# A vision-transformer layer on one core: pairs 6 and 7 run alike, and the experts' part of all 16 images moves to the end

## The chip, the core and the metric
The kernel runs on 1 core of a Trainium2 chip. The time is device microseconds of one launch; before the change it is 110.4 us, the median of 3 runs (110.29 to 110.53). Below, TensorE is PE (its weight loads are PEld), VectorE is DVE, ScalarE is ACT, GpSimd is POOL and SyncE is SP. Engines run their own instruction lists in order and meet at semaphores.

## The reference, cut to what matters
16 images are cut into 64 patches of 768 numbers; a linear layer makes 192 features of each, and a class token is put in front, so each image has 65 tokens. Then one transformer layer:

```
h = concat(cls, patchify(x) @ W + b)                       # 16 x 65 x 192
h = h + attention(layernorm(h))                            # 12 heads of 16, causal, @ Wo + bo
z = layernorm(h); Xn = z / |z|                             # soft mixture of 8 experts, 4 slots each
logits = Xn @ slot directions                              # 65 x 32
D = softmax(logits over tokens); C = softmax(logits over the 32 slots)
X_slots = D^T Xn                                           # 32 x 192 per image
H = gelu(X_slots @ W_down + b_down)                        # 24 hidden units per expert
Y_slots = H @ W_up + b_up
h = h + C @ Y_slots
```

The causal mask makes the class token attend only to itself, so what it gives is the same for all images.

## The kernel before, in words
All arithmetic is float32 (masks and idle fillers are bfloat16). The 16 images are worked in 8 pairs of 2, 128 patch tokens on the 128 partitions; the class token runs once, beside the first pairs. Each engine's order is written out by hand. For pairs 1 to 5 a software pipeline is used: `slot(t)` holds attention of pair t, routing of pair t-1, the embedding of pair t+2 and the slot inputs of pair t-2. After slot 5 there is a hand-written tail, in which pair 7's attention, the routing of pairs 5, 6 and 7, and the experts' part are woven together.

The steps of a pair in attention: `scores`, `largest_scores` and `subtract_largest` (DVE), `exponentials` (ACT, L1185, in two parts: g 0 is one third of the heads, g 1 two thirds, into the tile `probs`), `turn_probs` (PE, L520, six 128x128 transposes), copies to `probs_t` (`turned_probs` on ACT; for pairs 6 and 7 the second copy is `turned_late_probs` on DVE, L1006), `context` (PE, L529), `normalise_context` (DVE, L953), `turn_context`, `projection`, `residual_and_mean`. There is one `probs` tile: the exponentials of pair p wait for pair p-1's transposes and for its `p_sum`, the first instruction of `normalise_context` (L1188, L1189).

The second normalisation is `residual_and_mean`, `variance`, a power on POOL (L352), `norm2` (DVE, L911), which writes `xn`; POOL then makes `xn_rel` from it. It has one set of small tiles, so the pairs follow one another. PE turns `xn` (`turn_norm2`), ACT copies it into `xn_t`, and PE makes the logits. Routing gives `disp` (weights over tokens) and `comb` (weights over slots); both are turned (`turn_weights`), and `slot_inputs` multiplies `disp` by `xn_rel`; the result goes into `slots_t`.

The experts' part: `hidden_units` (PE, L643, 32 small matmuls for 8 images, into `hid_bank`), Gelu on ACT (L1283, two activations for 8 images), `spread_hidden` (DVE, L1048), `slot_outputs(c)` (PE, L652, 4 images each, four passes over 192 columns), `slot_biases(c)` (DVE, L1057, gives `y_slots`), `token_outputs(p)` (PE, L662), `token_residual(p)` (DVE, L1061), and `cls_outputs(c)` (PE, L673), which adds up the class rows over the four c in one bank. Before the change this part runs in two halves. Images 0 to 7: their hidden units stand in PE's list between `context(7)` and `turn_context(7)`, and slot outputs 0 and 1, token outputs 0 to 3 and `cls_outputs(0)` fill PE's waits in the routing of pairs 6 and 7. Images 8 to 15 follow at the end.

Exp and Gelu need different tables in ACT. `load_table` (L1140) issues a tiny activation whose function makes the table load happen. In the tail it is called for Gelu, for Exp, and for Gelu again.

Outputs: SP stores pairs 0 to 3 when four residuals are ready, pairs 4 and 5 after six, pair 7 after eight, and then the class rows; ACT stores pair 6. SP's last instruction waits for its four stores.

Of the kernel before, what the change touches and what calls it, by code (L numbers as in the profile page):

```python
# [31 lines left out]

GROUPS = B // 4

EARLY_IMAGES = B // 2

# [24 lines left out]
def vit_tower_kernel(nc, xt, wtok, pack_a, pack_b, pack_d, pack_c, out_tok, out_cls):  # L61
    with ExitStack() as ctx:
# [63 lines left out]
        probs = sb("probs", [128, RG, KC, SC])  # L126
# [5 lines left out]
        ln2_bn = sb("ln2_bn", [128, 6])  # L132
        ln2_mv = sb("ln2_mv", [128, 2])
        ln2_s = sb("ln2_s", [128, 6])
        xn = [sb("xn_0", [128, D]), sb("xn_1", [128, D])]
        xn_rel = [sb("xn_rel_0", [128, D]), sb("xn_rel_1", [128, D])]
        xn_t = sb("xn_t", [DC, KC, 129])
# [11 lines left out]
        last_d_max = sb("last_d_max", [64, 1])  # L149
        last_d_exp = sb("last_d_exp", [64, 129])  # L150
        last_d_sum = sb("last_d_sum", [64, 1])
        last_d_inv = sb("last_d_inv", [64, 1])
        last_disp = sb("last_disp", [128, 128])
        last_disp_t = sb("last_disp_t", [128, 64])
# [48 lines left out]
        def logits_bank(p):  # L203
            return o_ps if p == PAIRS - 2 else q_ps
# [18 lines left out]
         probs_ready, pt_ready, psum_ready, pinv_ready, ctx_ready, ctxt_ready, h1_ready, ln2_step, xn_ready,  # L223
# [4 lines left out]
             "ctxt_ready", "h1_ready", "ln2_step", "xn_ready", "xrel_ready", "xnt_ready", "cmax_ready", "dmax_ready",  # L228
# [3 lines left out]
        late_pt_ready = sem("late_pt_ready")  # L232
        last_dmax_ready, last_dexp_ready, last_dinv_ready, last_disp_ready = (
            sem(n) for n in ("last_dmax_ready", "last_dexp_ready", "last_dinv_ready", "last_disp_ready"))
        (slot_logits_done, token_logits_done, disp_turned, comb_turned, last_dispt_ready, last_inputs_done,
         last_slots_ready) = (
            sem(n) for n in ("slot_logits_done", "token_logits_done", "disp_turned", "comb_turned", "last_dispt_ready",
                             "last_inputs_done", "last_slots_ready"))
# [6 lines left out]
        WAIT_INPUTS, WAIT_COPY = 15, 4  # L245
# [22 lines left out]
        def _(sp):  # L268
# [17 lines left out]
        def _(pool):  # L286
# [65 lines left out]
            def norm2_powers(p):  # L352
                power(ln2_s[:, 2:4], ln2_s[:, 0:2], powers[:, 1:3], ln2_step, LN2_STEPS * p + 3)
# [31 lines left out]
        def _(pe):  # L385
# [134 lines left out]
            def turn_probs(p):  # L520
                for g, groups in enumerate((range(0, 1), range(1, RG))):
                    pe.wait_ge(probs_ready, 2 * p + g + 1)
                    for r in groups:
                        for m in range(KC):
                            at = (r - groups.start) * 2 + m
                            last = tr(s_ps[:, g, at * 128:(at + 1) * 128], probs[:, r, m, 1:1 + 128], ident[:, :])  # L526
                    last.then_inc(pt_done, 1)
# [27 lines left out]
            def logits_by_token(p):  # L555
                pe.wait_ge(xnt_ready, p + 1)
                pe.wait_ge(q_ready, min(p + 3, PAIRS))
                has(pe, dexp_ready, p if p < PAIRS - 2 else PAIRS - 2)
# [4 lines left out]
                two_chunks(logits_bank(p)[:, 0:NS], lambda k: xn_t[:, k, 0:128], lambda k: slot_dirs[:, k, 0, :])  # L563

            def logits_by_slot(p):
                mm(logits_bank(p)[0:64, 64:64 + 129], ident_b[:, 0:64], slot_mask[:, :], start=True, stop=False)
                two_chunks(logits_bank(p)[0:64, 64:64 + 129],
                           lambda k: slot_dirs[:, k, :, :].rearrange("p b s -> p (b s)"),
                           lambda k: xn_t[:, k, :], first=False).then_inc(ll_done, 1)

            def last_slot_logits():
                pe.wait_ge(xnt_ready, PAIRS)
                pe.wait_ge(dexp_ready, PAIRS - 2)
                mm(q_ps[0:64, 0:129], ident_b[:, 0:64], slot_mask[:, :], start=True, stop=False)
                two_chunks(q_ps[0:64, 0:129], lambda k: slot_dirs[:, k, :, :].rearrange("p b s -> p (b s)"),
                           lambda k: xn_t[:, k, :], first=False).then_inc(slot_logits_done, 1)

            def last_token_logits():
                two_chunks(t_ps[:, 0:NS], lambda k: xn_t[:, k, 0:128], lambda k: slot_dirs[:, k, 0, :])\
                    .then_inc(token_logits_done, 1)  # L580

            def turn_last_disp():
                pe.wait_ge(last_disp_ready, 1)
                pe.wait_ge(h1_ready, PAIRS)
                tr(k_ps[:, 0:128], last_disp[:, :], ident[:, :]).then_inc(disp_turned, 1)

            def turn_last_comb():
                pe.wait_ge(comb_ready, PAIRS)
                pe.wait_ge(cexp_ready, PAIRS)
                tr(t_ps[:, 0:128], comb[:, :, :, :].rearrange("p c b s -> p (c b s)"), ident[:, :]).then_inc(comb_turned, 1)  # L590
# [18 lines left out]

            def last_slot_inputs():  # L610
                pe.wait_ge(last_dispt_ready, 1)
                pe.wait_ge(xrel_ready, PAIRS)
                for kc in range(KC):
                    last = mm(k_ps[0:DC, kc * 64:(kc + 1) * 64], xn_rel[(PAIRS - 1) % 2][:, kc * DC:(kc + 1) * DC],
                              last_disp_t[:, :], start=True, stop=True)
                last.then_inc(last_inputs_done, 1)
# [35 lines left out]
            def slot_outputs(c):  # L652
                if c >= 2:
                    pe.wait_ge(y_ready, c + 1)
# [7 lines left out]
            def token_outputs(p):  # L662
                pe.wait_ge(combt_ready, p + 1)
                pe.wait_ge(ys_ready, p // 2 + 1)
                if p == 0:
                    pe.wait_ge(dexp_ready, PAIRS - 1)
                if p == 4:
                    pe.wait_ge(combt_ready, PAIRS)
                half = slice(64 * (p % 2), 64 * (p % 2) + 64)
                mm(y_bank[p][:, 0:D], comb_t[half, p, :], y_slots[half, p // 2, :], start=True, stop=True)\  # L670
                    .then_inc(y_done, 1)

            def cls_outputs(c):  # L673
                pe.wait_ge(ys_ready, c + 1)
                if c == 0:
                    pe.wait_ge(y_ready, 1)
# [61 lines left out]
            logits_by_token(PAIRS - 2)  # L738
            logits_by_slot(PAIRS - 2)
            slot_outputs(0)  # L740
            turn_norm2(PAIRS - 1, t_ps)
            slot_outputs(1)
            last_slot_logits()
            last_token_logits()
            turn_weights(PAIRS - 2)
            turn_last_disp()
            token_outputs(0)
            token_outputs(1)
            last_slot_inputs()
            token_outputs(2)  # L750
            token_outputs(3)
            slot_inputs(PAIRS - 2)
            cls_outputs(0)
            turn_last_comb()
            pe.wait_ge(last_slots_ready, 1)
            pe.wait_ge(slots_ready, PAIRS - 1)
            hidden_units(range(EARLY_IMAGES, B))
            cls_outputs(1)
            slot_outputs(2)
            slot_outputs(3)  # L760
            for p in range(4, 6):
                token_outputs(p)
            for p in range(6, PAIRS):
                token_outputs(p)
            cls_outputs(2)
            cls_outputs(3)

        @block.vector
        def _(dve):
# [12 lines left out]
            dve.memset(last_disp[:, :], 0.0)  # L782
# [118 lines left out]
            def residual_and_mean(p, bank):  # L901
# [4 lines left out]
                norm2_mean(ln2_bn, ln2_mv, h_all[:, p, :], ln2_step, LN2_STEPS * p)  # L906

            def variance(p):
                norm2_variance(ln2_mv, ln2_s, ln2_step, LN2_STEPS * p)

            def norm2(p):  # L911
                norm2_factor(ln2_s, ln2_step, LN2_STEPS * p)
                dve.wait_ge(ln2_step, LN2_STEPS * (p + 1))
                has(dve, xnt_done, p - 1)
                has(dve, xrel_ready, p - 1)
                dve.tensor_scalar(xn[p % 2][:, :], h_all[:, p, :], ln2_mv[:, 0:1], ln2_s[:, 5:6], ALU.subtract, ALU.mult)\  # L916
# [18 lines left out]
            def largest_logits(p):  # L935
                dve.wait_ge(ll_done, p + 1)
                has(dve, dexp_ready, p)
                dve.tensor_reduce(c_max[:, :], logits_bank(p)[:, 0:NS], AX.X, ALU.max, negate=True).then_inc(cmax_ready, 1)
# [469 lines left out]
```

## Time and profile before

| | us |
|---|---|
| median of 3 runs | 110.4 |
| the profiled execution's own time | 110.4 |
| its span, first to last instruction | 108.7 |
| PE busy | 98.9 (91%) |
| DVE busy | 75.6 (70%) |
| ACT busy | 51.6 (47%) |
| POOL busy | 28.0 (26%) |

The time holds 1.7 us that lie outside the span. PE's clock was granted in full for the whole span. In a timeline row the first number is the start, the second the length, "x4" is the number of instructions merged in the row, and the bracket is the idle time of the engine just before it and what ended that. A matmul in float32 is issued as several passes, which the rows count singly.

### The profile page before, as it was taken

The page shows a single profiled execution, that of the slowest core. Times are in us where ns is not written, and L with a number is a line of the kernel's source. Part 1 is how long each engine was busy: PE and PEld are TensorE (multiplying, and loading weights), DVE is VectorE, ACT ScalarE, POOL GpSimd, SP SyncE. Part 2 cuts the span into 40 slices and gives each one's busy share as a digit, 9 for nine tenths or more (in the row PEclk, how much of TensorE's full clock was granted, in tenths as well). Part 3 has the DMA queues.
Part 4 walks back from the last instruction along what each step waited for, and adds up shares of the span by engine and source line. Part 5 has one row for each costly group of instructions (what it writes and reads, how often), then busy time and mean ns, then how long its engine had stood idle before and what let it go on. Part 6 is the DMA issues. An engine that isn't in the chain of part 4 may idle for free.

```text
span 108.7 us, 3169 instructions
## 1 busy us (share of the span) xinstructions
PE 98.9 (91%) x1186; PEld 85.2 (78%) x1186; DVE 75.6 (70%) x277; ACT 51.6 (47%) x161; POOL 28.0 (26%) x65
## 2 busy tenths in 40 slices
PE   5878689998999999999999999999999996898791
PEld 4557677997899699979989998999787874685470
DVE  6605726959985895688578759856977968767552
ACT  1300360750365537536823843585472467867500
POOL 5710475018144004402230332044022002420000
DMA  2999500022004000400130040000000000000204
GB/s 71 368 312 320 179 0 6 3 45 106 0 0 145 6 0 3 145 6 0 26 125 0 6 128 23 0 0 6 0 0 0 9 0 0 6 3 0 106 38 149
DMA packets 2751, 6.36 MB, mean 59 GB/s; under 512 B 320, under 2 KB 1232, under 8 KB 2736
## 3 DMA queue, kind: packets, MB, share of 16 engines
q1 hardware_dynamic: 2160, 5.47, 15.9%
q10 hardware_dynamic: 576, 0.69, 1.8%
q8 instruction: 9, 0.15, 0.6%
q14 instruction: 6, 0.05, 0.2%
HBM read 5.36 MB, written 0.80 MB: 57 GB/s over the span
## 4 chain that ended last, share of the span: by engine, by line
PE 65%; DVE 13%; DMA 7%; ACT 5%; issue 5%; ACTq 1%; POOL 1%; DVEq 0%; POOLq 0%
PE q_ps L395 12%; PE t_ps L470 11%; PE k_ps L395 7%; DMA pa<-pack_a 7%; PE o_ps L395 6%; PE k_ps L483 5%; PE s_ps L526 4%; PE o_ps L390 3%; DVE v_pairs L948 3%; PE s_ps L657 3%; PE w_ps L606 2%; DVE ctx_n L963 2%; PE w_ps L395 2%; PE t_ps L390 1%; DVE p_inv L960 1%
## 5 line engine op out<-in xcount | busy, mean ns | idle before, releaser
L340 POOL TENSOR_TENSOR ln_s<-ln_s,powers 128x2 f32<-128x2 f32 x8 | 5.7, 708 | 36.6 <-DVE ln_s L817 36.6
L470 PE MATMUL t_ps<-wt,xt_next 128*128 128x192 f32 x72 | 12.7, 326 | 0.0
L470 PEld LDWEIGHTS t_ps<-wt,xt_next 128*128 128x128 f32 x72 | 11.5, 190 | 0.0
L340 POOL TENSOR_TENSOR ln_rstd<-ln_rstd,powers 128x1 f32<-128x1 f32 x8 | 4.4, 554 | 18.9 <-DVE ln_rstd L927 18.9
L1190 ACT ACTIVATE probs<-s_sub 128x260 f32<-128x260 f32 (+1 forms) x16 | 8.3, 526 | 1.9 <-DVE s_sub L897 0.9
L921 DVE TENSOR_TENSOR h_all<-t_ps,pa 128x192 f32<-128x192 f32 x7 | 2.5, 358 | 9.0 <-DMA pa<-pack_a 4.6
L897 DVE TENSOR_TENSOR s_sub<-s_ps,s_max 128x260 f32<-128x260 f32 (+1 forms) x16 | 8.6, 554 | 0.1
L891 DVE TENSOR_REDUCE s_max<-s_ps 128x12 f32<-128x780 f32 x8 | 7.7, 964 | 1.1 <-PE s_ps L515 1.0
L395 PE MATMUL q_ps<-ln_t,pb 96*96 96x128 f32 (+1 forms) x64 | 8.5, 274 | 0.0
L395 PE MATMUL k_ps<-ln_t,pb 96*96 96x128 f32 (+1 forms) x64 | 8.3, 271 | 0.0
L1172 ACT ACTIVATE q_t<-q_ps 96x256 f32<-96x256 f32 x8 | 3.0, 381 | 11.0 <-PE q_ps L395 11.0
L483 PE MATMUL k_ps<-pb,ln_t 96*64 96x96 f32 x128 | 7.8, 252 | 0.3 <-ACT k_heads L1180 0.3
L395 PEld LDWEIGHTS q_ps<-ln_t,pb 96*96 96x96 f32 (+1 forms) x64 | 7.7, 163 | 0.3 <-issue 0.2
L1207 ACT ACTIVATE ctx_t<-o_ps 96x256 f32<-96x256 f32 x7 | 2.7, 379 | 10.2 <-PE o_ps L390 10.2
L395 PEld LDWEIGHTS k_ps<-ln_t,pb 96*96 96x96 f32 (+1 forms) x64 | 7.4, 162 | 0.0
L1180 ACT ACTIVATE k_heads<-k_ps,head_mask 96x256 f32<-96x256 f32 x16 | 6.7, 467 | 1.0 <-PE k_ps L395 1.0
L483 PEld LDWEIGHTS k_ps<-pb,ln_t 96*64 96x64 f32 x128 | 6.3, 136 | 1.0 <-ACT k_heads L1180 0.5
L1201 ACT ACTIVATE probs_t<-s_ps 128x256 f32<-128x256 f32 (+1 forms) x14 | 6.5, 470 | 0.8 <-PE s_ps L526 0.8
L526 PE MATMUL s_ps<-ident,probs 128*128 128x128 f32 x48 | 6.8, 274 | 0.1
L395 PE MATMUL o_ps<-pc,ctx_t 96*128 96x192 f32 x28 | 6.4, 352 | 0.3 <-ACT ctx_t L1207 0.3
L361 POOL TENSOR_TENSOR xn_rel<-xn,cls_xn 128x192 f32<-128x192 f32 x8 | 4.7, 592 | 6.9 <-DVE xn L916 6.9
L538 PE MATMUL o_ps<-v_pairs,probs_t 128*64 128x34 f32 x168 | 6.5, 223 | 0.0
(243 smaller groups left out, 231.9 us busy)
## 6 DMA issues: line engine op xcount, KB each, us to landing
xt_next<-xt SPq DMA_DIRECT2D x7, 384.0 KB, 3.0
pc<-pack_c SPq DMA_DIRECT2D x1, 769.0 KB, 8.9
wt<-wtok SPq DMA_DIRECT2D x2, 288.0 KB, 4.1
pb<-pack_b SPq DMA_DIRECT2D x1, 432.0 KB, 7.9
xt_first<-xt ACTq DMA_DIRECT2D x2, 192.0 KB, 4.3
out_tok<-h_all SPq DMA_DIRECT2D x1, 384.0 KB, 2.3
pa<-pack_a ACTq DMA_DIRECT2D x1, 194.5 KB, 7.6
pd<-pack_d SPq DMA_DIRECT2D x1, 192.0 KB, 7.7
```

What stands on the lines that cost most here:

```text
L340: pool.tensor_tensor(dst, src, exponents, ALU.pow).then_inc(step, 1)
L361: pool.tensor_tensor(xn_rel[p % 2][:, :], xn[p % 2][:, :], cls_xn[:, :], ALU.subtract).then_inc(xrel_ready, 1)
L395: last = mm(dst, lhs(kc), rhs(kc), start=first and kc == 0, stop=kc == KC - 1)
L470: last = mm(bank[:, 0:D], x[:, c, :], wt[:, c, :], start=c == 0, stop=c == PC - 1)
L483: last = mm(k_ps[64 * e:64 * e + 64, b * DC:(b + 1) * DC], ln1_t[p % 2][0:DC, k, 64 * b:64 * b + 64], heads, start=k == 0, stop=k == KC - ...
L526: last = tr(s_ps[:, g, at * 128:(at + 1) * 128], probs[:, r, m, 1:1 + 128], ident[:, :])
L538: last = mm(bank[64 * b:64 * b + 64, i * VW:(i + 1) * VW], probs_t[:, r * KC + m, 64 * b:64 * b + 64], v_pairs[p % 2][:, b, i, :], start=T ...
L891: dve.tensor_reduce(s_max[:, :, :], scores_of(slice(0, RG)), AX.X, ALU.max).then_inc(smax_ready, 1)
L897: dve.tensor_tensor(s_sub[:, r], scores_of(r), s_max[:, r].unsqueeze(3).to_broadcast([128, r.stop - r.start, 4, TOK]), ALU.subtract)\
L1180: last = act.activation(k_heads[:, :, :, 1 + 64 * e:1 + 64 * e + 64], k_ps[0:DC, 0:256].rearrange("d (m b j) -> d m b j", m=KC, b=2), ACT. ...
L1190: act.activation(probs[:, r].rearrange("p r m j -> p (r m j)"), s_sub[:, r].rearrange("p r h j -> p (r h j)"), ACT.Exp, scale=SM_SCALE)\
L1201: act.activation(probs_t[:, pairs, :].rearrange("p i q -> p (i q)"), s_ps[:, g, 0:n], ACT.Copy)\
```

## The change
Attention, tiles and banks:

- `probs` becomes two tiles, one for even and one for odd pairs; the exponentials of pair p wait for what pair p-2 did with the tile. The six transposes are cut 3 and 3 (`PT`) where they were cut 2 and 4, with a wait before each transpose; the copies are 384 columns each where they were 256 and 512.
- `ln2_bn`, `ln2_mv`, `ln2_s`, their semaphore and `xn_t` are doubled.
- In the tail, `turn_probs(7)` goes ahead of `turn_context(6)`, `context(7)` ahead of `projection(6)`, and on DVE `normalise_context(7)` ahead of `residual_and_mean(6)`; `norm2(6)` goes behind `variance(7)`.

Pairs 6 and 7 now both take what pair 7 alone took before: slot logits and token logits apart, two banks for each of the steps, `last_*` tiles in pairs, slot inputs copied by DVE. The weights over slots of both pairs are made at the end by one reduction, one transpose and two copies.

The experts' part of all images stands behind the slot inputs of pair 7; there is one table load in the tail, for Gelu, behind the last exponential. Fourteen idle matmuls on zeros (`keep_clock`) are put in PE's list at waits. Residual 6 is done by PE (`token_sum`: the identity times `h_all`, added up in the bank of the output) and ACT copies the sum. Bank `k_ps` takes the class rows; pairs 0 to 3 share two output banks.

```diff
-            hid_bank = [s_ps[:, 0, :], q_ps]
+            hid_bank = [s_ps[:, 2, :], q_ps]
-        y_bank = [o_ps, s_ps[:, 0, :], s_ps[:, 1, :], s_ps[:, 2, :], t_ps, k_ps, w_ps, q_ps]
-        yc_ps = o_ps
+        y_bank = [s_ps[:, 0, 0:D], o_ps[:, 0:D], s_ps[:, 0, 0:D], o_ps[:, 0:D], t_ps[:, 0:D], q_ps[:, 0:D],
+                  w_ps[:, 0:D], s_ps[:, 1, 0:D]]
+        yc_ps = k_ps
@@ SP
-            for first, end in ((0, 4), (4, PAIRS - 2), (PAIRS - 1, PAIRS)):
-                sp.wait_ge(y_ready, end)
+            for ready, first, end in ((4, 0, 4), (6, 4, PAIRS - 2), (7, PAIRS - 1, PAIRS)):
+                sp.wait_ge(y_ready, ready)
@@ PE
+                for g, first, end in ((0, 0, PT), (1, PT, HP)):
+                    for i in range(first, end):
+                        r, m = divmod(i, KC)
+                        pe.wait_ge(probs_ready, 2 * p + min(r, 1) + 1)
+                        last = tr(s_ps[:, g, (i - first) * 128:(i - first + 1) * 128], probs[p % 2][:, r, m, 1:1 + 128],
+                                  ident[:, :])
+            def token_sum(p):
+                mm(y_bank[p], ident[:, :], h_all[:, p, :], start=True, stop=False)
@@ PE, the tail after slot_inputs(PAIRS - 4)
+            turn_probs(PAIRS - 1)
             turn_context(PAIRS - 2, o_ps)
-            turn_probs(PAIRS - 1)
+            context(PAIRS - 1, k_ps)
             projection(PAIRS - 2, o_ps)
-            context(PAIRS - 1, k_ps)
-            hidden_units(range(0, EARLY_IMAGES))
             turn_context(PAIRS - 1, k_ps)
+            keep_clock(WAIT_TURN, spare)
             projection(PAIRS - 1, k_ps)
             turn_weights(PAIRS - 3)
+            keep_clock(WAIT_NORM2, spare)
             turn_norm2(PAIRS - 2, t_ps)
             slot_inputs(PAIRS - 3)
+            keep_clock(WAIT_TURN, spare)
+            turn_norm2(PAIRS - 1, k_ps)
+            last_slot_logits(0)
+            last_slot_logits(1)
+            last_token_logits()
+            turn_last_disp(0)
+            keep_clock(WAIT_TURN, spare)
+            turn_last_disp(1)
+            last_slot_inputs(0)
+            last_slot_inputs(1)
+            pe.wait_ge(slots_ready, LAST)
+            hidden_units(range(0, EARLY_IMAGES))
+            pe.wait_ge(last_slots_ready, 2)
+            hidden_units(range(EARLY_IMAGES, B))
+            token_sum(PAIRS - 2)
+            turn_last_comb()
             slot_outputs(0)
             slot_outputs(1)
             token_outputs(0)
             token_outputs(1)
             cls_outputs(0)
             slot_outputs(2)
             slot_outputs(3)
+            for p in range(2, PAIRS):
+                token_outputs(p)
+            for c in range(1, GROUPS):
+                cls_outputs(c)
@@ DVE, the tail after largest_logits(PAIRS - 3)
+            normalise_context(PAIRS - 1, k_ps)
             residual_and_mean(PAIRS - 2, o_ps)
-            normalise_context(PAIRS - 1, k_ps)
             variance(PAIRS - 2)
             routing_weights(PAIRS - 3)
             residual_and_mean(PAIRS - 1, k_ps)
             variance(PAIRS - 1)
+            norm2(PAIRS - 2)
+            norm2(PAIRS - 1)
+            largest_last_slot_logits(0)
+            largest_last_slot_logits(1)
+            last_slot_weights(0)
+            last_slot_weights(1)
+            turned_last_disp(0)
+            largest_last_token_logits()
+            turned_last_disp(1)
+            last_slot_inputs(0)
+            last_slot_inputs(1)
+            last_token_weights()
             dve.wait_ge(const_a, EXPERT_MASK)
             spread_hidden(range(0, EARLY_IMAGES))
+            spread_hidden(range(EARLY_IMAGES, B))
             slot_biases(0)
             slot_biases(1)
             token_residual(0)
+            token_residual(1)
             slot_biases(2)
             slot_biases(3)
+            token_residual(2)   # then 3, 4, 5 and 7
@@ ACT, the tail after slot_inputs(PAIRS - 4)
+            turned_probs(PAIRS - 1)
             turned_context(PAIRS - 2, o_ps)
             routing(PAIRS - 3)
+            turned_context(PAIRS - 1, k_ps)
+            turned_weights(PAIRS - 3)
+            turned_norm2(PAIRS - 2, t_ps)
+            turned_norm2(PAIRS - 1, k_ps)
+            slot_inputs(PAIRS - 3)
+            last_slot_exponentials(0)
+            last_slot_exponentials(1)
+            last_token_exponentials()
             load_table(ACT.Gelu, 2)
             act.wait_ge(hid_done, 1)
             hidden_units(range(0, EARLY_IMAGES))
-            load_table(ACT.Exp, 1)
-            load_table(ACT.Gelu, 2)
             act.wait_ge(hid_done, 2)
             hidden_units(range(EARLY_IMAGES, B))
+            turned_last_comb()
+            act.wait_ge(y_done, PAIRS - 1)
+            act.activation(h_all[:, PAIRS - 2, :], y_bank[PAIRS - 2], ACT.Copy).then_inc(y6_ready, 1)
```

## Rows read from the trace of the kernel before

**Rows 1.** the page, first line: span of the profiled execution.
```profile
span 108.7 us, 3169 instructions
```

**Rows 2.** busy table by stretch: start:end, length, PE, PEld, DVE, ACT, POOL, clock, DMA.
```profile
30.00:40.00 10.00, 9.88 (x129) 8.87 (x128) 8.09 (x32) 4.95 (x18) 2.44 (x4) 1.00 0.13 41
...
90.00:95.00 5.00, 3.48 (x25) 2.77 (x25) 3.95 (x19) 4.04 (x10) 1.92 (x3) 1.00 0.00 0
```

**Rows 3.** timeline, last stretch (start us, length us, engine, line, operation).
```profile
102.54 0.49 DVE L1052 TENSOR_TENSOR hidden<-hid_act,expert_mask 128x128 f32<-128x128 f32 x2 [0.89 <-ACT hid_act L1286]
...
102.97 1.54 PE L657 MATMUL s_ps<-pc,hidden 128*128 128x192 f32 x8 [0.58 <-DVE hidden L1052]
103.90 0.36 DVE L1059 TENSOR_TENSOR y_slots<-s_ps,pc 128x192 f32<-128x192 f32 x1 [0.87 <-PE s_ps L657]
...
104.44 0.43 PE L670 MATMUL t_ps<-y_slots,comb_t 64*128 64x192 f32 x1
...
105.67 0.82 PE L677 MATMUL o_ps<-y_slots,cls_comb_t 128*16 128x192 f32 x4
...
106.53 0.35 DVE L1132 TENSOR_TENSOR cls_out<-o_ps,cls_h 16x192 f32<-16x192 f32 x1 [0.26 <-PE o_ps L677]
```

**Rows 4.** timeline, one middle slot, copies of probabilities and their reader.
```profile
63.45 0.97 ACT L1201 ACTIVATE probs_t<-s_ps 128x256 f32<-128x256 f32 x2
...
65.28 0.85 PE L538 MATMUL o_ps<-v_pairs,probs_t 128*64 128x34 f32 x22
```

**Rows 5.** timeline, pair 7's attention, 85 to 90 us.
```profile
85.27 0.26 ACT L1229 ACTIVATE comb_t<-w_ps 64x128 f32<-64x128 f32 x1
...
86.03 0.55 PE L606 MATMUL w_ps<-disp_t,xn_rel 128*96 128x64 f32 x4
...
86.18 0.95 ACT L1190 ACTIVATE probs<-s_sub 128x260 f32<-128x260 f32 x2 [0.65 <-DVE p_sum L956]
...
87.87 0.69 DVE L1009 COPY probs_t<-s_ps 128x512 f32<-128x512 f32 x1 [0.82 <-PE s_ps L526]
...
88.70 0.89 PE L538 MATMUL k_ps<-v_pairs,probs_t 128*64 128x34 f32 x24
...
89.77 0.14 DVE L956 TENSOR_TENSOR p_sum<-k_ps,probs 128x12 f32<-128x12 f32 x1
```

**Rows 6.** timeline, routing of pairs 6 and 7, 94 to 102 us.
```profile
94.96 0.38 DVE L916 TENSOR_SCALAR xn<-h_all,ln_mv,ln_s 128x192 f32<-128x192 f32 x1
...
95.60 0.38 PE L390 MATMUL t_ps<-ident,xn 128*96 128x128 f32 x2
...
98.70 0.29 ACT L1246 ACTIVATE c_exp<-t_ps,c_max 128x32 f32<-128x32 f32 x1 [0.64 <-DVE c_max L1039]
...
99.36 1.28 ACT L1142 ACT_TABLE_LOAD   x1
...
99.99 0.47 DVE L1044 TENSOR_SCALAR slots_t<-k_ps,cls_xn_t 96x64 f32<-96x64 f32 x2
...
101.00 0.51 ACT L1234 ACTIVATE slots_t<-w_ps,cls_xn_t 96x64 f32<-96x64 f32 x2
...
101.66 0.43 PE L395 MATMUL q_ps<-slots_t,pc 96*32 96x32 f32 x27
```

**Rows 7.** timeline of TensorE alone, short blocks in a row, 99 to 101 us.
```profile
99.88 0.60 PE L670 MATMUL s_ps<-y_slots,comb_t 64*128 64x192 f32 x4
100.41 0.55 PE L606 MATMUL w_ps<-disp_t,xn_rel 128*96 128x64 f32 x4
```

**Rows 8.** DMA issues: queue, transfers, KB each, us from issue to landing.
```profile
out_tok<-h_all SPq DMA_DIRECT2D x1, 384.0 KB, 2.3
...
out_cls<-cls_out SPq DMA_DIRECT2D x1, 12.0 KB, 1.4
```

**Rows 9.** busy table by stretch, output transfers at the end.
```profile
106.50:107.00 0.50, 0.00 (x0) 0.00 (x0) 0.35 (x1) 0.00 (x0) 0.00 (x0) 1.00 0.84 313
107.00:107.50 0.50, 0.00 (x0) 0.00 (x0) 0.00 (x0) 0.00 (x0) 0.00 (x0) 1.00 1.08 366
```

More of the change, by code:

```diff
@@ L568, in logits_by_slot @@
+                two_chunks(q_ps[0:64, 64:64 + 129],
                            lambda k: slot_dirs[:, k, :, :].rearrange("p b s -> p (b s)"),
[L569 to L576, printed above, removed]
@@ L578, in last_token_logits @@
-            def last_token_logits():
[L579 to L585, printed above, removed]
+                           lambda k: xn_t[p % 2][:, k, :], first=False).then_inc(ll_done, 1)
@@ new lines, in last_token_logits, with turn_last_disp @@
+            def last_token_logits():
+                for i in range(2):
+                    last = two_chunks(t_ps[:, i * NS:(i + 1) * NS], lambda k: xn_t[i][:, k, 0:128],
+                                      lambda k: slot_dirs[:, k, 0, :])
+                last.then_inc(token_logits_done, 1)
+            def turn_last_disp(i):
+                pe.wait_ge(last_disp_ready, i + 1)
+                if i == 0:
+                    pe.wait_ge(slots_ready, LAST)
+                tr(last_weights_bank[i][:, 0:64], last_disp[i][:, :], ident[0:64, 0:64]).then_inc(disp_turned, 1)
@@ L587, in turn_last_comb, with last_slot_inputs @@
+            def last_slot_inputs(i):
+                pe.wait_ge(last_dispt_ready, i + 1)
+                pe.wait_ge(xrel_ready, LAST + i + 1)
+                for kc in range(KC):
+                    last = mm(last_weights_bank[i][0:DC, kc * 64:(kc + 1) * 64], xn_rel[i][:, kc * DC:(kc + 1) * DC],
+                              last_disp_t[i][:, :], start=True, stop=True)
+                last.then_inc(last_inputs_done, 1)
             def turn_last_comb():
-                pe.wait_ge(comb_ready, PAIRS)
@@ L608, in slot_inputs @@
                 last.then_inc(xx_done, 1)
[L610 to L616, printed above, removed]
             def slot(t):
@@ L1036, in largest_last_token_logits, with last_slot_inputs @@
+            def last_slot_inputs(i):
+                dve.wait_ge(last_inputs_done, i + 1)
+                p = LAST + i
+                for kc in range(KC):
+                    last = dve.tensor_scalar(slots_t[:, kc, 2 * p:2 * p + 2, :].rearrange("d b s -> d (b s)"),
+                                             last_weights_bank[i][0:DC, kc * 64:(kc + 1) * 64], cls_xn_t[:, kc, 0:1], None, ALU.add)
+                last.then_inc(last_slots_ready, 1)
             def largest_last_token_logits():
@@ new lines, in last_token_weights @@
+            def last_token_weights():
+                dve.wait_ge(last_cexp_ready, 1)
+                dve.reciprocal(last_c_inv[:, :], last_c_sum[:, :]).then_inc(last_cinv_ready, 1)
+                dve.wait_ge(last_cinv_ready, 1)
+                dve.wait_ge(dc_done, LAST)
+                for i in range(2):
+                    last = dve.scalar_tensor_tensor(comb[:, i], last_c_exp[:, i, :].unsqueeze(1).to_broadcast([128, 2, NS]),
+                                                    last_c_inv[:, i:i + 1], block_mask[:, :, :], ALU.mult, ALU.mult)
+                last.then_inc(last_comb_ready, 1)
@@ L1210, in turned_norm2 @@
                 act.wait_ge(xnt_done, p + 1)
-                has(act, ll_done, p)
-                act.activation(xn_t[:, :, 0:128], chunks_of(bank), ACT.Copy).then_inc(xnt_ready, 1)
+                has(act, ll_done, p - 1)
+                act.activation(xn_t[p % 2][:, :, 0:128], chunks_of(bank), ACT.Copy).then_inc(xnt_ready, 1)
             def routing(p):
```

247 lines of the change are left out of this document (100 added, 147 removed).

## The prediction

> **What bounds the kernel now.** I read the first line of the page: the span is 108.7 us of a profiled time of 110.4 us, so 1.7 us lie outside it [rows 1]. The profiled time equals the median. The busy table by stretch then splits the kernel in two: in the middle PE is busy 9.88 of 10 us, and in the tail it is not (3.48 of 5 us from 90 to 95) [rows 2]. The middle gains only if PE gets less work there; the tail is a chain over all engines, and the change is in the tail. The timeline of the end shows the last chain: DVE spreads the hidden units at 102.54, PE starts slot outputs 2 and 3 at 102.97 (after the wait for DVE), token outputs at 104.44, the last class outputs at 105.67, and the class residual starts at 106.53, released by PE [rows 3]. From there to the end of the span are 108.7 - 106.53 = 2.17 us: 0.35 of DVE and a 12 KB store that takes 1.4 us to land [rows 3, 8], and the end of the launch.
>
> So two numbers decide: how much earlier PE can start the first slot output of the common experts' part than 102.97 (the lead), and how much longer PE's last stretch gets, since it now also holds what had been spread over earlier waits (the growth).
>
> **The middle.** The copies of the turned probabilities are 256 and 512 columns, 0.97 us together, end at 64.42, and are first read at 65.28 [rows 4]. Two copies of 384 are the same 768 columns; 0.86 us of cover remain. If the cover were gone, a late copy would cost what it is late, below 0.5 us (half the pair of copies) a pair. PE has four more waits in each pair's transposes, 32 in all. They are satisfied. The nearest row is the 1.54 us of eight passes of two slot outputs, which has waits inside [rows 3]; a break of over 0.02 us at a wait would be seen there, so 0 to 32 x 0.02 = 0.6 us. I take 0. A cleared tile less and one more small ACT copy lie beside PE: 0. Two `probs` tiles bring nothing while PE is full.
>
> **The lead, step by step.**
> 1. Exponentials of pair 7. ACT had its previous copy begun at 85.27 (0.26) and began the first exponential at 86.18, released by `p_sum` [rows 5]. With two tiles this wait goes. The next limit is ACT itself, so about 85.4: 0.76 earlier. But PE is in `slot_inputs(4)` (86.03, 0.55, four passes) [rows 5]; its transposes follow from about 86.45 and are through at 87.33. The DVE copy shrinks from 0.69 (512 columns, begun at 87.87) to about 0.56 (384; 0.69 scaled on its part over columns) and begins at 87.36. It ends at 87.92, and `context(7)` begins at 88.06 instead of 88.70 [rows 5]: 0.64 earlier.
> 2. `normalise_context(7)` no longer stands behind pair 6's statistics. It began at 89.77, 0.18 after the 0.89 us of context were over [rows 5]. Now it would begin 0.03 after: 0.15 of which I take 0.1. The lead is 0.75, and pair 7's second norm keeps it (its pow and variance follow in the old order). On DVE `norm2(6)` now stands behind `variance(7)`; it delays `xn` of pair 6 by over a microsecond, to 93.7, but only pair 6's turn waits, and that has until `xn` of pair 7.
> 3. `xn` of pair 7 began at 94.96 (0.38), so was there at 95.34, and was turned only at 95.60, as PE was in slot outputs 0 [rows 6]. That work is gone from there, which gives 0.15 more: the turn starts near 94.7, and the slot inputs' copy on DVE, which ran from 99.99 to 100.46 [rows 6], ends 0.9 earlier, at 99.57. The 14 idle matmuls lie in PE's waits. A pass of 192 columns goes in 0.16 (below), so they are at most 14 x 0.16 = 2.2 us; if there were no waits, the two before `turn_norm2(7)` are the ones on the path, 0.3.
> 4. Hidden units of images 8 to 15. PE began them at 101.66, 0.15 after ACT's copy of pair 6's slot inputs, which ended at 101.51 [rows 6]. Pair 6 is now done beside pair 7, so the new start is 99.57 + 0.15 = 99.72, and they are through at 100.2.
> 5. The table load. The last exponential began at 98.70 and the load at 99.36 (1.28) [rows 6]. The load was hidden: after it came PE's pair 6. Now two exponentials (0.65) stand after the reduction, which DVE starts late as it copies pair 6's turned weights first: I get 98.12 for the first, 98.77 for the load, 100.06 for its end and 100.19, with the small activation, for Gelu. So PE and the load come out level, at 100.2. The two loads removed had bought nothing: each stood before an ACT step that waited for PE or DVE anyway. Bounds: if only PE decided, the first four images' outputs need hidden units that are ready at 99.5, 0.7 earlier; if the reduction slips behind the two copies, 0.5 later.
> 6. Gelu 100.19, spread, slot output 0 at 100.94. The old start was 102.97: a lead of 2.03.
>
> The Trainium skill, "ScalarE: Activation LUTs", section "What ACT_TABLE_LOAD costs", puts a switch at about 2.66 us, of which 1.38 is a drain. The load in the trace is 1.28 [rows 6], and none of the three in the tail shows such a drain. By the page two switches fewer would be a great gain of ACT's time, and the one on the path would cost 1.4 more than in my sum (112.6).
>
> **The growth.** The slot bias at 103.90 starts 0.04 after four of the eight passes are done, and all eight take 1.54 from 102.97 [rows 3]; so a pass of 192 columns goes in (104.51 - 103.86)/4 = 0.16, and the last result comes 0.24 after it. Two token outputs side by side hold PE for 0.43 (four passes, 0.60 until the last result) [rows 3, 7]. One class output is two passes, 0.32. New in the last stretch: slot outputs 0 and 1 (8 x 0.16 = 1.28), token outputs 0 to 3 (2 x 0.43 = 0.86), class outputs 0 and 1 (0.64): 2.78. Two waits for biases fall away for most (0.17 + 0.19), one stays (0.19). Between short blocks PE loses more: the four passes at 99.88 are out at about 100.28, as their last result is at 100.48, and the next block starts at 100.41 although all it needs had been there [rows 7]. That is 0.13 a block; the new stretch has five or six such seams and the old one one. I take 0.1 each for five (0.5), with 0 and 0.8 as ends. Old: 102.97 to 106.51 = 3.54. New: 3.54 + 2.78 - 0.36 + 0.5 = 6.46. Growth 2.9 (2.4 to 3.2).
>
> DVE has four biases and seven residuals of 0.36 in those 6.4 us and isn't late; residual 6 on PE costs two passes before slot output 0, in its wait, and saves DVE one of the last. ACT's copy for it comes after the last Gelu and holds nobody but its own store.
>
> **Sum.** Growth 2.9 less lead 2.03 = +0.9 on the span: 109.6, time 111.3. Half of the seams may vanish where PE's list runs ahead; I say 111.2.
>
> **The output stores** are the second way to the same end. Pairs 0 to 3 (384 KB) used to leave at 101.7, beside compute; they now wait for residual 3, at about 105.95, so all 780 KB leave within two microseconds. The most that moved at the end was 366 GB/s [rows 9], so 0.80 MB need 2.2 us; from 106.75 (stores of 105.7 moved data from 106.5) to 108.95. Before, the data were through at about 107.9, 0.8 ahead of the end; so the stores alone give 109.7, level with the compute chain. The Trainium skill, "DMA: Bandwidth & Descriptors", section "Issuing engines are not separate DMA queues", says that stores issued from two engines interleave on the same 16 DMA engines; by that rule ACT's store of pair 6 saves no transfer time, and the sum of bytes is right.
>
> **Rivals.**
> - *Stores bound* (17%): the class rows queue behind 768 KB and the rate is nearer to 300 GB/s (313 and 366 in two half microseconds [rows 9]): 2.7 us, end at 110.2, time 111.9. For: all go at once. Against: the 384 KB store alone took 2.3 us to land [rows 8], of which 1.4 is what 12 KB take too.
> - *The lead wins, faster* (13%): Gelu isn't held by the load and starts at 99.6, so that slot output 0 starts near 100.3, a lead of 2.7, and PE has no seams (growth 2.4). This decides for the change once lead exceeds growth: 110.4 - 0.3 = 110.1. For: hidden units of images 0 to 7 are early. Against: the load can't begin before the last exponential, and every step from the reduction on must be 0.6 faster.
> - *Level* (13%): lead 2.3 with growth 2.4, or the like: 110.4.
> - *The drain of the page* (2%): 112.6. Against it stands each load row.
>
> My forecast, 110.7 to 111.7, has 55%.
>
> **Numbers.** 111.2 us; the range 110.3 to 112.0 takes in the stores and part of the faster case. Faster and slower mean by over 0.2%, about what a measurement can tell. From the cases: faster 0.13, same 0.14, slower 0.73.
>
> **What would show it.** Pair 7's first exponential near 85.4 and `context(7)` near 88.1; `xn` of pair 7 turned near 94.7; one load, its end within 0.3 of the end of the second hidden units; slot output 0 near 100.9; then PE without a wait over 0.2 until about 107.4, in seams of 0.1; the 384 KB store issued near 106. Wrong if slot output 0 starts before 100.5, if the last stretch is under 6 us, or if the middle moves.

## The result: 1.4% slower, and the profile after

The changed kernel takes 111.87 us (median of 12 runs, 111.12 to 112.92), the kernel before 110.46 in the 12 runs taken with it. The ratio is 1.0136, 95% interval 1.0102 to 1.0171. Ratios here and below leave out executions over 1.5% above the fastest of their kernel: of these, two of the changed kernel and four of the kernel before. The forecast was 111.2 us, range 110.3 to 112.0. The profiled execution took 111.74 us with a span of 110.0 us, so 1.74 us lie outside it, as before.

The timeline of the tail around pair 7's attention and second norm, changed kernel (start, length, engine, line, operation):

```profile
84.76 0.33 PE L620 MATMUL w_ps<-ident,disp 128*128 128x128 f32 x1
...
85.51 0.94 ACT L1212 ACTIVATE probs<-s_sub 128x260 f32<-128x260 f32 x2
...
88.02 0.89 PE L548 MATMUL k_ps<-v_pairs,probs_t 128*64 128x34 f32 x24 [0.48 <-ACT probs_t L1223]
...
88.95 0.17 DVE L971 TENSOR_TENSOR p_sum<-k_ps,probs 128x12 f32<-128x12 f32 x1 [0.74 <-PE k_ps L548]
...
94.17 0.38 DVE L931 TENSOR_SCALAR xn<-h_all,ln_mv,ln_s 128x192 f32<-128x192 f32 x1
...
94.60 0.42 PE L400 MATMUL k_ps<-ident,xn 128*96 128x128 f32 x2
```

These answer to [rows 5, 6]. The first exponential of pair 7 no longer carries a wait for `p_sum`; it starts at 85.51 instead of 86.18, `context(7)` at 88.02 instead of 88.70. `xn` of pair 7 starts at 94.17 instead of 94.96 and is turned as soon as it is there, at 94.60 instead of 95.60.

The same timeline's last stretch:

```profile
98.48 1.28 ACT L1164 ACT_TABLE_LOAD   x1
...
99.36 0.50 PE L405 MATMUL q_ps<-slots_t,pc 96*32 96x32 f32 x32
...
99.89 0.45 ACT L1311 ACTIVATE hid_act<-s_ps,pc 128x32 f32<-128x32 f32 x2
...
100.26 0.90 DVE L1070 TENSOR_TENSOR hidden<-hid_act,expert_mask 128x128 f32<-128x128 f32 x4 [0.37 <-ACT hid_act L1311]
...
100.61 1.57 PE L670 MATMUL s_ps<-pc,hidden 128*128 128x192 f32 x8
101.56 0.36 DVE L1077 TENSOR_TENSOR y_slots<-s_ps,pc 128x192 f32<-128x192 f32 x1 [0.41 <-PE s_ps L670]
...
102.11 0.43 PE L685 MATMUL s_ps<-y_slots,comb_t 64*128 64x192 f32 x1
...
103.11 1.57 PE L670 MATMUL s_ps<-pc,hidden 128*128 128x192 f32 x8
...
104.61 0.43 PE L685 MATMUL s_ps<-y_slots,comb_t 64*128 64x192 f32 x1
...
105.36 0.32 PE L685 MATMUL w_ps<-y_slots,comb_t 64*128 64x192 f32 x1
...
105.84 1.15 PE L694 MATMUL k_ps<-y_slots,cls_comb_t 128*16 128x192 f32 x6
...
107.02 0.35 DVE L1154 TENSOR_TENSOR cls_out<-k_ps,cls_h 16x192 f32<-16x192 f32 x1 [0.37 <-PE k_ps L694]
```

These answer to [rows 3, 6]. The single table load runs from 98.48 to 99.76 and the first Gelu starts behind it at 99.89; the hidden units of images 8 to 15 are issued at 99.36. Slot output 0 starts at 100.61, where slot output 2 started at 102.97 before. From there PE is busy without a break until 107.00, and the class residual starts at 107.02, 0.49 later than 106.53.

But the span grew by 1.3. The rest is behind the class residual. DMA issues of the changed kernel (transfers, KB each, us from issue to landing):

```profile
out_tok<-h_all SPq DMA_DIRECT2D x1, 384.0 KB, 2.4
...
out_tok<-h_all SPq DMA_DIRECT2D x1, 192.0 KB, 2.7
out_tok<-h_all ACTq DMA_DIRECT2D x1, 96.0 KB, 2.4
out_tok<-h_all SPq DMA_DIRECT2D x1, 96.0 KB, 2.6
out_cls<-cls_out SPq DMA_DIRECT2D x1, 12.0 KB, 2.2
```

and its busy table over the last 3.5 us (the last two columns are the busy share of the DMA engines and GB/s):

```profile
106.50:107.00 0.50, 0.49 (x3) 0.10 (x1) 0.15 (x1) 0.00 (x0) 0.00 (x0) 1.00 0.53 203
107.00:107.50 0.50, 0.00 (x0) 0.00 (x0) 0.35 (x1) 0.00 (x0) 0.00 (x0) 1.00 1.06 406
107.50:108.00 0.50, 0.00 (x0) 0.00 (x0) 0.00 (x0) 0.00 (x0) 0.00 (x0) 1.00 0.93 326
108.00:108.50 0.50, 0.00 (x0) 0.00 (x0) 0.00 (x0) 0.00 (x0) 0.00 (x0) 1.00 1.01 360
108.50:109.00 0.50, 0.00 (x0) 0.00 (x0) 0.00 (x0) 0.00 (x0) 0.00 (x0) 1.00 0.96 298
109.00:110.00 1.00, 0.00 (x0) 0.00 (x0) 0.00 (x0) 0.00 (x0) 0.00 (x0) 0.72 0.01 3
```

The 12 KB of class rows take 2.2 us to land instead of the 1.4 of [rows 8], because 768 KB are under way: the DMA engines are full from 107 to 109, against about 1 us of that before [rows 9]. The two experiments on the stores, below, show that this is the cause. From the start of the class residual to the end of the span are 2.98 us, not 2.17.

The executions differ by up to 1.5 us before the tail even begins, also between kernels that are equal up to there (the mark below stands at 83.83 in one and at 85.31 in another; the difference is there at 24 us already, and its cause is open). So I measure the kernels from one instruction that stands ahead of every change in the tail, the first transpose of `turn_weights(4)` (84.67 before, 84.76 after), in the profiled execution of each, as far as its clock held up to the class residual. The end is the span, which is given to 0.1 us:

| from `turn_weights(4)`, us | `context(7)` | last table load | slot output 0 (* slot output 2) | class residual | end | residual to end |
|---|---|---|---|---|---|---|
| before | 4.03 | 14.69 | *18.30 | 21.86 | 24.03 | 2.17 |
| changed | 3.26 | 13.72 | 15.85 | 22.26 | 25.24 | 2.98 |
| no 384 KB store | 3.26 | 13.73 | 15.85 | 22.27 | 24.56 | 2.29 |
| before, late 384 KB store | 4.01 | 14.67 | *18.29 | 21.84 | 24.97 | 3.13 |
| no table load | 3.26 | none | 15.55 | 21.86 | 24.74 | 2.88 |
| one `probs` | 3.84 | 14.31 | 16.43 | 22.85 | 25.75 | 2.90 |
| in halves | 3.25 | 13.72 | *17.34 | 21.25 | 24.17 | 2.92 |
| halves, tokens early | 3.27 | 13.74 | *17.94 | 21.86 | 23.99 | 2.13 |
| the same, residual 6 on DVE | 3.26 | 13.73 | *17.62 | 21.53 | 23.70 | 2.17 |
| before, two `probs` | 3.71 | 14.41 | *18.02 | 21.58 | 23.83 | 2.25 |

Changed less before: compute +0.40, stores +0.81, together +1.21 us. The middle of the kernel didn't move: from the context product of pair 1 to that of pair 5 it takes 40.14 us before (35.14 to 75.28) and 40.13 after (35.23 to 75.36).

### The profile page after: what moved, and what is told of

Read it like the earlier page. It is cut to its first block, busy times and chain, and to the rows that moved or that the text cites. A ratio compares the mean times of both kernels' runs of the same rounds, so it can differ in the third digit from the quotient of the medians.

```text
span 110.0 us, 3180 instructions
## 1 busy us (share of the span) xinstructions
PE 101.0 (92%) x1201; PEld 87.4 (79%) x1201; DVE 75.6 (69%) x276; ACT 48.4 (44%) x156; POOL 28.0 (25%) x65
## 4 chain that ended last, share of the span: by engine, by line
PE 66%; DVE 14%; DMA 7%; ACT 5%; issue 3%; ACTq 1%; POOL 1%; DVEq 0%; POOLq 0%
PE q_ps L405 12%; PE t_ps L480 11%; PE k_ps L405 7%; DMA pa<-pack_a 7%; PE o_ps L405 5%; PE k_ps L493 5%; PE s_ps L535 4%; PE o_ps L400 3%; DVE v_pairs L963 3%; PE s_ps L670 3%; DVE ctx_n L978 2%; PE t_ps L400 2%; PE w_ps L628 2%; PE w_ps L405 2%; DVE p_inv L975 2%
## 5 line engine op out<-in xcount | busy, mean ns | idle before, releaser
L1223 ACT ACTIVATE probs_t<-s_ps 128x384 f32<-128x384 f32 x14 | 6.2, 490 | 0.9 <-PE s_ps L535 0.9
```

What stands on the lines that cost most here:

```text
L1223: act.activation(probs_t[:, pairs, :].rearrange("p i q -> p (i q)"), s_ps[:, g, 0:n], ACT.Copy)\
```

## Experiments

Theory A: the lead is real, the longer last stretch eats more than it, and the bunched stores add their own part. Rivals: the tail behind the class residual is longer for another reason; the table load hides or costs more than its row; a lost clock.

**The changed kernel again.** No edit.

> The changed kernel once more, beside the others. Both theories: 1.0136 of before within 0.004, class residual (DVE, L1154) about 0.5 us later than before's 106.53, end of the span 3.0 us after its start.

Ratio 1.0185 (1.0105 to 1.0264), median 112.52. From the mark, the class residual came 1.2 us later than in the first profile, which wasn't expected: the granted clock had fallen. Busy table by stretch of this run (the column ahead of the last two is PE's granted clock):

```profile
98.00:99.00 1.00, 0.86 (x64) 0.69 (x64) 0.96 (x7) 1.00 (x1) 0.00 (x0) 0.97 0.06 16
99.00:100.00 1.00, 1.00 (x24) 0.85 (x11) 0.62 (x4) 0.99 (x6) 0.00 (x0) 0.50 0.00 0
...
101.00:102.00 1.00, 1.00 (x5) 1.00 (x4) 0.25 (x1) 0.03 (x1) 0.00 (x0) 0.50 0.00 0
102.00:103.00 1.00, 1.00 (x8) 0.75 (x6) 0.32 (x2) 0.00 (x0) 0.00 (x0) 0.82 0.00 0
```

0.50 is 1.2 GHz. The first eight slot output passes take 2.52 us here and 1.57 at 2.4 GHz. Six of the 18 executions of the changed kernel, four of them among the six of this run, have a mean granted clock of 0.985 or less, so this ratio holds some of it; it isn't what separates the two profiles above, which both ran at 1.00 up to the class residual.

**Stores, taken away and put in.**

```diff
 # changed kernel: pairs 0 to 3 aren't stored (left out of the output)
-for ready, first, end in ((4, 0, 4), (6, 4, PAIRS - 2), (7, PAIRS - 1, PAIRS)):
+for ready, first, end in ((6, 4, PAIRS - 2), (7, PAIRS - 1, PAIRS)):
 # kernel before: pairs 0 to 3 stored with pairs 4 and 5
-for first, end in ((0, 4), (4, PAIRS - 2), (PAIRS - 1, PAIRS)):
-    sp.wait_ge(y_ready, end)
+for ready, first, end in ((6, 0, 4), (6, 4, PAIRS - 2), (8, PAIRS - 1, PAIRS)):
+    sp.wait_ge(y_ready, ready)
```

> The changed kernel without the store of pairs 0 to 3 (384 KB are not written out), SP waits for three stores. Theory A (the loss is half a longer last stretch of TensorE, half the bunched stores): the class rows land about 1.4 us after their issue again instead of 2.2, the time from the start of the class residual to the end falls from 2.98 to about 2.2, ratio to before 1.005 to 1.008. Rival B (the tail behind the class residual is longer for another reason, such as the end of the launch): 2.98 stays, ratio 1.013.

> The kernel before, with the store of pairs 0 to 3 held back until residual 5 (y_ready 6), some 4 us later, nothing else changed. Theory A: compute is untouched (class residual at 106.5), the class rows land about 2.2 us after issue instead of 1.4, so +0.7 to +0.8 us: ratio 1.006 to 1.008. Rival B: no change, 1.000.

Ratios 1.0111 (1.0068 to 1.0155) and 1.0097 (1.0048 to 1.0146), both above what was expected (1.005 to 1.008 and 1.006 to 1.008), though their intervals reach into it. The table is sharper: without the store, compute is unmoved (22.27) and the end comes 0.68 earlier; the kernel before, with its compute unmoved (21.84), ends 0.94 later when the store is late. Its DMA issues:

```profile
out_tok<-h_all SPq DMA_DIRECT2D x1, 384.0 KB, 2.3
out_tok<-h_all SPq DMA_DIRECT2D x1, 192.0 KB, 2.7
out_tok<-h_all ACTq DMA_DIRECT2D x1, 96.0 KB, 2.3
out_tok<-h_all SPq DMA_DIRECT2D x1, 96.0 KB, 2.5
out_cls<-cls_out SPq DMA_DIRECT2D x1, 12.0 KB, 2.1
```

The small store at the end takes 2.1 us to land in a kernel in which nothing but the moment of one store was changed. Another 0.2 of the 0.94 lies ahead of its issue: SP was still issuing the store before it until 107.20, and issued the class rows at 107.25, 0.23 after the class residual had ended; in the kernel before it is 0.02. That settles this part.

**Token outputs 2 and 3 first.** In the changed kernel they go ahead of slot outputs 2 and 3, residuals 2 and 3 ahead of biases 2 and 3.

> The changed kernel with token outputs 2 and 3 ahead of slot outputs 2 and 3, and residuals 2 and 3 ahead of slot biases 2 and 3. TensorE's work is the same; the 384 KB store is issued at about 104.4 instead of 105.9. Theory A: the class residual stays at 107.0 (up to 107.2, as token output 2 waits for residual 0), the end comes 2.2 to 2.5 us after it: ratio 1.007 to 1.010. Rival B: as the changed kernel, 1.013 or a little over.

Ratio 1.0195 (1.0119 to 1.0272), not the 1.007 to 1.010 expected. The stores were cured: the class rows landed in 1.4 us and residual to end was 2.11. But token output 2 uses the bank of token output 0 and waited for its residual, and the six token outputs no longer run in one piece: from the first token output to the class residual 5.80 us, against 4.91 in the changed kernel. PE's clock was at 0.50 for some 3 us ahead of that stretch and back at 1.00 in nearly all of it.

**The same, in banks that are free** (`t_ps` and `q_ps` for pairs 2 and 3), class output 0 moved to the end.

> The changed kernel (one table load, all 16 images at the end) with token outputs 2 and 3 in free banks right behind 0 and 1, ahead of slot outputs 2 and 3, and class output 0 moved to the other class outputs. TensorE's work is the same. Theory A: class residual within 0.3 us of the changed kernel's, the stores start about 1.5 us earlier and 0.5 to 0.8 us are gained at the end: ratio 1.006 to 1.010 where the clock holds. Rival: 1.013.

Ratio 1.0078 (1.0042 to 1.0115), against 1.0136 (1.0102 to 1.0171) for the changed kernel; the intervals still touch, so the gain is read from the trace. Residual to end is 2.15, as in the kernel before. (This profile too had the clock at 0.50 for some 3 us, so only its end is read.)

**No table load.** The hidden units go through Identity in place of Gelu, so the load is left out (and Gelu with it).

```diff
-            load_table(ACT.Gelu, 2)
-    ... ACT.Gelu, bias=b_down[:, g:g + 1])
+    ... ACT.Identity, bias=b_down[:, g:g + 1])
```

> The changed kernel without the Gelu table load in the tail; the hidden units go through Identity with the bias instead of Gelu, so the numbers are not the reference's. Theory A (the one load is partly on the path, and level with TensorE for images 8 to 15): Gelu's place starts near 99.3 instead of 99.9, slot output 0 near 100.0 instead of 100.6, then TensorE's fixed 6.4 us: class residual near 106.4, 0.5 to 0.6 us less in all. Rival B (the load is hidden by the second hidden units): 0.1 or less. Rival C (a drain of 1.4 us behind each load is on the path): 1.5 us or more.

Ratio 1.0025 (0.9977 to 1.0074). Slot output 0 comes 0.30 earlier and the class residual 0.40 earlier. In this execution the load of 1.28 us costs 0.4 on the path: mostly hidden behind the hidden units, and no drain of its own length behind it. The times say more: from 1.0136 (1.0102 at least) to 1.0025 (1.0074 at most) are 1.2 us, and 0.3 at the least, where the two traces differ by 0.50 at the end. The two ratios were not taken together, and what the load costs beyond 0.4 is open.

**One `probs` tile again.**

```diff
-    probs = [sb("probs_0", ...), sb("probs_1", ...)]
+    probs = [sb("probs", ...)] * 2
-    has(act, pt_done, 2 * p - 3 + g); has(act, psum_ready, p - 1)
+    has(act, pt_done, 2 * p - 1 + g); has(act, psum_ready, p)
```

> The changed kernel with one probs tile and the old waits of the exponentials, all else as changed. Theory A: pair 7's first exponential waits for p_sum again (from 85.5 to about 86.2), the context of pair 7 starts 0.5 to 0.6 us later, and since pair 7 is the chain all the way to the hidden units, slot output 0 and the end come 0.5 to 0.6 us later: ratio 0.005 above the changed kernel. Rival: another wait in the tail (norm2 or the load) takes it up, no change.

Ratio 1.0164 (1.0113 to 1.0216). `context(7)` 0.58 later, slot output 0 0.58 later, class residual 0.59 later: so the earlier exponentials go through the whole tail unspoiled. The timeline shows the old wait come back:

```profile
87.14 0.95 ACT L1212 ACTIVATE probs<-s_sub 128x260 f32<-128x260 f32 x2 [0.63 <-DVE p_sum L971]
```

**No idle matmuls.** The four `keep_clock` calls in the tail (fourteen matmuls) are taken out.

> The changed kernel without the fourteen idle matmuls in the tail. If they lie wholly in waits, the time is the same where the clock holds (slot output 0 within 0.1 us). If they are what keeps TensorE's clock, the granted clock falls to half somewhere from 92 to 103 us in this kernel and the time is 1 us or more longer. In one look at the changed kernel the granted clock was 0.50 from 99 to 102.5 even with them.

Ratio 1.0407 (1.0307 to 1.0506). Its busy table by stretch:

```profile
92.00:94.00 2.00, 0.66 (x6) 0.60 (x6) 1.71 (x9) 0.49 (x3) 1.29 (x2) 0.98 0.00 0
94.00:96.00 2.00, 1.86 (x10) 1.37 (x10) 0.18 (x1) 0.96 (x4) 0.59 (x1) 0.50 0.01 4
...
103.00:104.00 1.00, 1.00 (x5) 1.00 (x4) 0.13 (x1) 0.54 (x2) 0.00 (x0) 0.50 0.00 0
104.00:105.00 1.00, 1.00 (x7) 0.83 (x5) 0.36 (x1) 0.00 (x0) 0.00 (x0) 0.92 0.00 0
```

After a stretch in which PE is busy 0.66 of 2 us, the clock is 1.2 GHz from 94 to past 104. None of its six runs kept the full clock. `context(7)` and `xn` come at 3.27 and 9.42 from `turn_weights(4)`, as with the idle matmuls (3.26, 9.41), so the ten matmuls ahead of `xn` cost nothing. The next two don't either: `turn_norm2(7)` starts 0.05 after `xn` is there (94.55 and 94.60). The last two may cost up to 0.1: behind them the turn of pair 7's `disp` starts 0.15 after DVE's last write (97.50 and 97.65).

**In two halves again**, with the new attention tail: Gelu and Exp loads around `turned_weights(5)`.

```diff
@@ PE
             turn_context(PAIRS - 1, k_ps)
-            keep_clock(WAIT_TURN, spare)
+            hidden_units(range(0, EARLY_IMAGES))
             projection(PAIRS - 1, k_ps)
...
             last_slot_inputs(1)
+            slot_outputs(0)
-            hidden_units(range(0, EARLY_IMAGES))
             hidden_units(range(EARLY_IMAGES, B))
+            slot_outputs(1)
@@ ACT
             turned_context(PAIRS - 1, k_ps)
+            load_table(ACT.Gelu, 2)
+            hidden_units(range(0, EARLY_IMAGES))
             turned_weights(PAIRS - 3)
+            load_table(ACT.Exp, 1)
```

> The changed kernel with the experts' part of images 0 to 7 again in its own half: hidden units in the place of the two idle matmuls before projection(7), a Gelu load, the two Gelus and an Exp load in ACT's idle time around turned_weights(5) (it waits 1.5 us before and 1.5 us after it), spread behind norm2(7), slot output 0 ahead of the second hidden units and slot output 1 right behind them. Theory A (the loss is the growth of the last stretch; the two loads saved were worth nothing): slot output 2 starts within 0.5 us of the changed kernel's slot output 0 plus token outputs (about 101.5), 1.3 us of TensorE work leave the last stretch, the class residual starts near 105.4 (against 107.0), span near 108.2, ratio 0.995 to 1.003. Rival B (the single table load is what helps, two more loads cost their 1.3 us each on the path): ratio above 1.02.

Ratio 0.9992 (0.9944 to 1.0040): the whole loss is gone. ACT's timeline:

```profile
89.75 1.28 ACT L1163 ACT_TABLE_LOAD   x1
91.05 0.20 ACT L1163 ACTIVATE table<-table 128x1 f32<-128x1 f32 x1
91.16 0.45 ACT L1310 ACTIVATE hid_act<-s_ps,pc 128x32 f32<-128x32 f32 x2
91.50 0.22 ACT L1248 ACTIVATE disp_t<-w_ps 128x64 f32<-128x64 f32 x1
91.74 0.27 ACT L1250 ACTIVATE comb_t<-w_ps 64x128 f32<-64x128 f32 x1
92.03 1.28 ACT L1163 ACT_TABLE_LOAD   x1
```

The two extra loads fit ACT's idle time: the last load starts at 13.72 with or without them. The class residual comes 1.01 earlier than in the changed kernel, less than the 1.6 I had written down, since PE has no wait left from its first slot output on (it is busy all of 97 to 105 us there). The stores still bunch (2.92).

**Halves, with the stores early** (token outputs 2 and 3 first, in banks that are free), once with the identity matmul for pair 6 and once with residual 6 on DVE.

> The version in halves with only the token outputs, their banks and the residuals reordered; the identity matmul and ACT's copy of pair 6 stay. Theory A: -0.8 us from the stores alone, ratio 0.991 to 0.995. Rival: the order costs TensorE what the stores give, as in the run with token outputs 2 and 3 moved that waited for residual 0: ratio 0.998.

> The version in halves, with token outputs 2 and 3 ahead of slot outputs 2 and 3 in banks that are free by then (t_ps and q_ps, so they don't wait for residuals 0 and 1), residuals 2 and 3 ahead of slot biases 2 and 3, and residual 6 on DVE again (no identity matmul, no ACT copy). Theory A: the 384 KB store leaves some 2.5 us earlier and the class rows land 1.4 us after issue (-0.8), TensorE, which has no wait left there, loses the 0.33 us of the identity matmul: end 1.0 to 1.1 us before the version in halves, ratio 0.988 to 0.992. Rival: the seams between shorter blocks cost the 0.3 us again, ratio 0.993.

Ratios 0.9970 (0.9924 to 1.0016) and 0.9981 (0.9948 to 1.0013). Residual to end is 2.13 and 2.17, so 0.8 of it is won; the seams between shorter token blocks give 0.6 back (21.25 to 21.86), and leaving out the identity matmul wins 0.33 (21.53). The sum, 0.33 us below the kernel before in the profiles, can't be told from it in the times. My expectations (0.991 to 0.995 and 0.988 to 0.992) were too good, as they left out the seams.

**Two `probs` tiles in the kernel before**, alone.

> The kernel before with the two probs tiles and the looser waits of the exponentials alone. Theory A: pair 7 comes 0.6 us earlier up to its slot inputs, as in the changed kernel, and in the old order TensorE does pair 6's slot inputs behind pair 7's, so that the end gains 0.3 to 0.6 us: ratio 0.995 to 0.997. Rival: pair 6's routing sets the start of the second hidden units, and pair 7's lead is lost: ratio 1.000.

Ratio 0.9965 (0.9923 to 1.0007), which isn't told from 1. `context(7)` comes 0.32 earlier and the class residual 0.28 earlier: half of what the same edit brings in the new tail (0.58). That PE turns pair 7's probabilities first there, and behind `turn_context(6)` in the old tail, would explain it; it was not tried alone.

## Why the prediction was right

The way it gave was right: PE's last stretch grew by more than its start moved forward, and the stores were a second way to the same end. That 111.2 came near the median is in part luck. The compute sum was 0.5 us too long (+0.9, measured +0.4), and the crowd of stores, which then set the end, wasn't in that sum; the way over the stores was 0.3 too short (109.7, measured 110.0).

**The lead** was forecast at 2.03 us and is 2.36 by the clock of the two profiles (102.97 to 100.61), 2.45 from `turn_weights(4)`. Step 1: 0.64 forecast for `context(7)`, 0.68 measured. The second norm and its turn: 94.7 forecast, 94.60 measured. Step 4: the second hidden units at 99.72 forecast, 99.36 measured; the steps from the logits on took 0.26 less than the sum had. Step 5: the load was expected from 98.77 and began at 98.48; "PE and the load come out level" holds, and without the load 0.3 to 0.4 is won in the traces, within the bound of 0.7.

**The growth** was forecast at 2.9 us; class residual less first slot output is 3.56 before and 6.41 after, so 2.85. The five seams at 0.1 turn out as three larger ones. Slot outputs 0 and 1 hold PE for 1.50 us up to the next block (100.61 to 102.11), where eight passes of 0.16 are 1.28; the first pair of token outputs for 0.57 (0.43 of work), class output 0 for 0.43 (0.32 of work): 0.47 together. Inside a block of one kind there is none: three pairs of token outputs in one piece take 1.23 us (104.61 to 105.84), 0.41 a pair.

So compute came out at +0.40, where the sum had +0.9, and nearly all of that is the lead.

**The stores** are the term that was mis-sized. The forecast had their data through at 108.95, and they were, at about 109.0. It then put 0.8 us from there to the end of the span, as in the kernel before, and called the two ways level at 109.7. It was 1.0, and about as much in the kernel before with the late store. So the end came at 110.0, and not as the later of two equal chains: compute alone would have ended at 107.02 + 2.17 = 109.2, and the stores added 0.81. "Stores bound" was the rival with 17%, at 111.9 us; it is the mechanism that set the end, but with 348 GB/s (mean of 107 to 109) and not the 300 it was priced with. The rule cited beside it (the Trainium skill, "DMA: Bandwidth & Descriptors", section "Issuing engines are not separate DMA queues") holds in this trace: ACT's 96 KB took 2.4 us to land in the crowd instead of the 1.8 of the kernel before, though they left from another queue.

**The faster case** needed a lead over the growth; the lead was 2.4 and the growth 2.85. Its condition that the load doesn't hold Gelu would have given 0.4 in the traces; it wasn't met, as Gelu began at 99.89 and not at 99.6. Of the three old loads two were as free as the prediction said: putting two back cost nothing (the last load starts at 13.72 with or without them). The Trainium skill's 2.66 us a switch ("ScalarE: Activation LUTs", section "What ACT_TABLE_LOAD costs") isn't borne out: in the run in halves the first function of the new set starts 0.02 us behind a load, at 91.05, and the second load starts 0.02 behind the last copy.

What stays open: the profiles differ by 1.21 to 1.34 us and the medians by 1.4, which the interval (1.1 to 1.9 us) covers; a part may be executions in which the clock falls for a while. The sum had no term for that: the idle matmuls were priced at 0 to 0.3 us, and what is lost without them wasn't.

## What to carry to other kernels

Work that fills another chain's waits is free, as far as this kernel shows; gathered at the end it costs its full length. Before batching it to save a fixed cost, find where that cost lies: the two table loads saved here lay in idle time of an engine that waited anyway.

A step moved late moves its stores late too. Sum the bytes that will leave in the last microseconds, and time the last small store behind all of them, not beside them.

Measure two tails from a common instruction ahead of the change, as the start of an execution can move by a microsecond on its own.

## What the hardware showed that was not expected

A 12 KB store landed 1.4 us after issue when 384 KB had been issued in the 1.2 us before it (kernel before, 105.72 to 106.90), and 2.1 to 2.2 us after it when 768 KB had been issued in the 1.4 to 1.5 us before it, in both kernels. SP also took longer to issue it: 0.33 us in the first case, 0.58 and 0.66 in the second.

PE's granted clock fell to 1.2 GHz in the tail in some executions of the changed kernel, from about 99 us for some 3 us. PE had been busy 1.29 of 2 us from 92 to 94, but so it had been in the profile in which the clock held, and it was busy all of 94 to 98 in both; why it fell in one and not in the other is open. Without the idle matmuls it was lower in all six runs and cost 3.3 us up to the class residual in the profiled one (25.59 against 22.26). So in this tail fourteen matmuls on zeros, which cost 0.1 us at most, are worth more than the whole lead of 2.45.

The kernel before loses the clock too. Its mean over the span was below 0.99 in 12 of 23, 15 of 23 and 17 of 37 executions taken beside these runs, against 6 of 18 of the changed kernel and 1 of 36 of the three versions in halves. No trace shows where it falls in the kernel before.

A float32 token output of 192 columns on half the rows, paired with one on the other half, took 0.57 us to the start of the next block when the pair stood alone (102.11 to 102.68), and 0.41 a pair when three pairs followed each other (104.61 to 105.84). In the kernel before, two pairs took as long as these three (104.44 to 105.67), with a wait for biases in them.
